# First rows moved between the weight loads of one stage, and a new engine order in the last attention of a four-layer block

### What does this kernel compute?

```python
# layer L2
y = Z + summary
mu = jnp.mean(y, axis=-1, keepdims=True)
var = jnp.mean((y - mu) ** 2, axis=-1, keepdims=True)
Z2 = (y - mu) / jnp.sqrt(var + LN_EPS) * gamma + beta
...
gate = _mx_linear(x2d, gate_w)          # both operands rounded in blocks of 32
up = _mx_linear(x2d, up_w)
h = jax.nn.silu(gate) * up
out = _mx_linear(h, down_w)
# layer L3, attention: D = 512, NH = 16 heads of 32
q = rms_norm(linear(x, q_w, q_b), norm_q_w).reshape(B, L, NH, HD)
k = rms_norm(linear(ctx_txt, k_w, k_b), norm_k_w).reshape(B, -1, NH, HD)
v = linear(ctx_txt, v_w, v_b).reshape(B, -1, NH, HD)
k_img = rms_norm(linear(ctx_img, k_img_w, k_img_b), norm_k_img_w).reshape(B, -1, NH, HD)
v_img = linear(ctx_img, v_img_w, v_img_b).reshape(B, -1, NH, HD)
out = (attention(q, k, v) + attention(q, k_img, v_img)).reshape(B, L, DIM)
return linear(out, o_w, o_b)
```

### What does the change do?

In stage_L2 SyncE issues five loads, then the moves of sequences 0 and 1, four loads, the move of sequence 2, the other seven loads, and the other moves. In stage_L3_attention the order of the ring and of all four engines is changed: a projection's four steps are split around the transposes of a group's heads, the outputs of a group come later, the turning of the next x earlier, and copies, inverses and exponentials are split to follow. What is computed stays the same.

```diff
--- before.py
+++ after.py
@@ -3206,12 +3206,23 @@
 
             @program.sync
             def _(sp):
-                for t in range(FC):
-                    sp.dma_start(whole[:, t * 3:(t + 1) * 3, :].rearrange("p n d -> p (n d)"), k.rounded[t]) \
-                        .then_inc(unit_in[t * PARTS // FC], 16)
-                for i in range(B):
+                def load(lo, hi):
+                    for t in range(lo, hi):
+                        sp.dma_start(whole[:, t * 3:(t + 1) * 3, :].rearrange("p n d -> p (n d)"), k.rounded[t]) \
+                            .then_inc(unit_in[t * PARTS // FC], 16)
+
+                def move(i):
                     sp.wait_ge(res_made, i + 1)
                     into_tiles(k, sp, rt, i, arrived)
+
+                load(0, 5)
+                move(0)
+                move(1)
+                load(5, 9)
+                move(2)
+                load(9, FC)
+                for i in range(3, B):
+                    move(i)
                 for dst, src in zip([third.last, *early.kv, third.ctx[:]], weights):
                     sp.dma_start(dst, src).then_inc(third_in, 16)
                 for i in range(NT):
@@ -3617,15 +3628,14 @@
             n, more = b + 1, b + 1 < B
             for g in range(G):
                 if more:
-                    order += [[("k", n, 0)], [("k", n, 2)], [("q", n)], [("v", n, 2)]][g]
+                    order += [[("k", n, 0), ("x", n)], [("k", n, 2)], [("v", n, 0)], []][g]
                 elif g == 0:
                     order += [("o", b - 1)]
-                order += [("t", b, GH * g + j) for j in range(GH)]
-                if more:
-                    order += [[("x", n), ("k", n, 1)], [("v", n, 0)],
-                              [("v", n, 1)] + [("kT", n, fb) for fb in range(KC)] + [("qT", n)], []][g]
-                if b > 0 and more and g == 3:
-                    order += [("o", b - 1)]
+                heads = [("t", b, GH * g + j) for j in range(GH)]
+                beside = [[("k", n, 1)], [("q", n)], [("v", n, 1)], [("o", b - 1)] if b > 0 else []][g] if more else []
+                order += heads[0:2] + beside + heads[2:4]
+                if more and g == 2:
+                    order += [("kT", n, fb) for fb in range(KC)] + [("qT", n), ("v", n, 2)]
         order += [("o", B - 1), ("x0",)]
         R = Ring(k, "a3_ring", [k.bank[4], k.bank[5], k.bank[7]], order)
         head = lambda b, g, j: (b * G + g) * GH + j
@@ -3700,27 +3710,28 @@
             @block.tensor
             def _(pe):
 
-                def product(bank, m, columns, w, signal):
-                    for kc in range(KC):
+                def product(bank, m, columns, w, signal, lo=0, hi=KC):
+                    for kc in range(lo, hi):
                         mm = nc.tensor.matmul(bank[0:m, :], columns[:, kc], w[:, kc, :], start=(kc == 0), stop=(kc == KC - 1))
-                    return mm.then_inc(signal, 1)
+                    if hi == KC:
+                        mm.then_inc(signal, 1)
 
                 def turn_rows(bank, t, signal):
                     for kc in range(KC):
                         mm = nc.tensor.transpose(bank[:, kc * S:(kc + 1) * S], t[:, kc * P:(kc + 1) * P], k.ident[0:S, 0:S])
                     mm.then_inc(signal, 1)
 
-                def keys(b, c):
+                def keys(b, c, *share):
                     if b > 0:
                         pe.wait_ge(c_in[c], 16 * b)
                     pe.wait_ge(*R.free("k", b, c))
                     lo, m = KEYS[c]
-                    product(R.bank("k", b, c), m, cx[:, :, lo:lo + m], wks[part(c)], R.fills("k", b, c))
-
-                def values(b, c):
+                    product(R.bank("k", b, c), m, cx[:, :, lo:lo + m], wks[part(c)], R.fills("k", b, c), *share)
+
+                def values(b, c, *share):
                     pe.wait_ge(*R.free("v", b, c))
                     lo, m = KEYS[c]
-                    product(R.bank("v", b, c), m, cx[:, :, lo:lo + m], wvs[part(c)], R.fills("v", b, c))
+                    product(R.bank("v", b, c), m, cx[:, :, lo:lo + m], wvs[part(c)], R.fills("v", b, c), *share)
 
                 def last_image_keys():
 
@@ -3732,12 +3743,12 @@
                     pe.wait_ge(*R.free("x", b))
                     turn_rows(R.bank("x", b), xn, R.fills("x", b))
 
-                def queries(b):
+                def queries(b, *share):
                     if b == 0:
                         pe.wait_ge(w_in, 9 * 16)
                     pe.wait_ge(*R.empty("x", b))
                     pe.wait_ge(*R.free("q", b))
-                    product(R.bank("q", b), S, xnT, wqs, R.fills("q", b))
+                    product(R.bank("q", b), S, xnT, wqs, R.fills("q", b), *share)
 
                 def turn_keys(b):
                     pe.wait_ge(k_made, b + 1)
@@ -3765,8 +3776,8 @@
                         nc.tensor.matmul(s_bank[j][0:S, 0:T], qT[lane, g, :], kT[lane, g, :], start=True, stop=True) \
                             .then_inc(scored, 1)
 
-                def turn_heads(b, g):
-                    for j in range(GH):
+                def turn_heads(b, g, heads=range(GH)):
+                    for j in heads:
                         h = GH * g + j
                         if (b, g) == (B - 1, G - 1) and j >= 2:
                             pe.wait_ge(last_normed, j - 1)
@@ -3803,10 +3814,20 @@
                         mm = nc.tensor.transpose(R.bank("x0")[:, kc * P:(kc + 1) * P], x0[:, kc * P:(kc + 1) * P], k.ident[:])
                     mm.then_inc(R.fills("x0"), 1)
 
-                def project_out(b):
+                def project_out(b, *share):
                     pe.wait_ge(oT_made, b + 1)
                     pe.wait_ge(*R.free("o", b))
-                    product(R.bank("o", b), S, oT, wos, R.fills("o", b))
+                    product(R.bank("o", b), S, oT, wos, R.fills("o", b), *share)
+
+                def turn_heads_beside(b, g, share, behind=1):
+
+                    turn_heads(b, g, [0, 1])
+                    share(0, 2)
+                    turn_heads(b, g, [2])
+                    share(2, KC - behind)
+                    turn_heads(b, g, [3])
+                    if behind:
+                        share(KC - behind, KC)
 
                 last_image_keys()
                 for c in range(2):
@@ -3823,32 +3844,33 @@
                     n = b + 1
                     scores(b, 1)
                     keys(n, 0)
-                    turn_heads(b, 0)
+                    if b > 0:
+                        outputs(b - 1, 3)
                     turn_x(n)
-                    keys(n, 1)
-                    outputs(b, 0)
+                    turn_heads_beside(b, 0, lambda *share: keys(n, 1, *share))
 
                     scores(b, 2)
                     keys(n, 2)
-                    turn_heads(b, 1)
+                    outputs(b, 0)
+                    turn_heads_beside(b, 1, lambda *share: queries(n, *share))
+
+                    scores(b, 3)
                     values(n, 0)
                     outputs(b, 1)
-
-                    scores(b, 3)
-                    queries(n)
-                    turn_heads(b, 2)
-                    values(n, 1)
-                    outputs(b, 2)
+                    turn_heads_beside(b, 2, lambda *share: values(n, 1, *share), 0)
                     turn_keys(n)
                     turn_queries(n)
-                    values(n, 2)
+                    values(n, 2, 0, 2)
 
                     scores(n, 0)
-                    turn_heads(b, 3)
+                    values(n, 2, 2, KC)
+                    outputs(b, 2)
                     if b > 0:
-                        project_out(b - 1)
-                    outputs(b, 3)
+                        turn_heads_beside(b, 3, lambda *share: project_out(b - 1, *share))
+                    else:
+                        turn_heads(b, 3)
                 scores(B - 1, 1)
+                outputs(B - 2, 3)
                 project_out(B - 2)
                 scores(B - 1, 2)
                 turn_heads(B - 1, 0)
@@ -3920,14 +3942,16 @@
                     dve.wait_ge(qsq, b + 1)
                     dve.tensor_scalar(qss[:], qss[:], 1.0 / D, EPS, ALU.mult, ALU.add).then_inc(msq, 1)
 
-                def scale_keys(b):
+                def scale_keys(b, chunks=range(3)):
                     dve.wait_ge(powed, b * 2 + 1)
-                    for c, (lo, m) in enumerate(KEYS):
+                    for c in chunks:
+                        m = KEYS[c][1]
                         ins = dve.scalar_tensor_tensor(ks[0:m, c, :], ks[0:m, c, :], kr[0:m, c:c + 1],
                                                        nkb[part(c)][0:m, :], ALU.mult, ALU.mult)
                         if c < 2:
                             step(ins)
-                    ins.then_inc(k_made, 1)
+                        else:
+                            ins.then_inc(k_made, 1)
 
                 def scale_queries(b):
```

(119 more changed lines are left out.)

### What does the profiler show before the change?

How to read it: one execution, slowest core, us unless ns; L and a number is a source line. 1 busy time by engine, 2 the same in 40 slices (tenths; PEclk the granted TensorE clock), 3 DMA queues, 4 the chain that set the end, 5 groups by cost and what they waited for, 6 DMA issues and landing times. The chain is left out here.

```text
span 2366.9 us, 29039 instructions
## 1 busy us (share of the span) xinstructions
PE 2210.2 (93%) x9817; PEld 1164.3 (49%) x9817; DVE 1341.8 (57%) x3425; ACT 780.8 (33%) x2033; POOL 790.6 (33%) x783
## 2 busy tenths in 40 slices
PE   8999999998999999899997999499998899998899
PEld 4455455555445655555554454144443444444454
DVE  5554344214415847467866467596752555556787
ACT  1134344313102212355554221111110456556333
POOL 3665445312402403443322433210000556657000
PEclk9999999998999999899996899699999899999899
DMA  7024400004348865422104512402002211211000
GB/s 203 1 84 151 164 21 13 1 0 132 111 155 292 293 224 192 120 63 74 60 21 136 213 61 93 194 7 100 5 9 78 67 49 53 58 35 52 13 14 15
DMA packets 102105, 214.78 MB, mean 91 GB/s; under 512 B 19588, under 2 KB 40484, under 8 KB 100040
## 3 DMA queue, kind: packets, MB, share of 16 engines
q1 hardware_dynamic: 94536, 195.61, 24.5%
q0 software_dynamic: 7424, 17.32, 2.5%
HBM read 156.75 MB, written 51.18 MB: 88 GB/s over the span
## 5 line engine op out<-in xcount | busy, mean ns | idle before, releaser
L4087 POOL TENSOR_SCALAR a_p<-a_p,a_li 100x257 f32<-100x257 f32 x252 | 188.5, 766 | 110.8 <-DVE a_li L3950 110.8
L638 POOL TENSOR_SCALAR a_shared<-a_shared,a_li 128x361 f32<-128x361 f32 x104 | 131.8, 1267 | 182.1 <-DVE a_li L545 182.1
L3705 PE MATMUL bank<-l_early,a_ctx 128*128 128x512 f32 (+1 forms) x384 | 179.8, 614 | 0.0
L3255 PE MATMUL bank<-l_weights,l_xT 128*128 128x512 f32 x384 | 171.6, 601 | 0.7 <-ACTq L3502 0.7
L3255 PEld LDWEIGHTS bank<-l_weights,l_xT 128*128 128x128 f32 x384 | 73.8, 193 | 94.2 <-issue 93.0
L2738 POOL TENSOR_TENSOR e_v<-e_triple,e_inv 128x768 f32<-128x768 f32 x18 | 36.6, 2032 | 224.4 <-DVE e_inv L2705 224.4
L3705 PEld LDWEIGHTS bank<-l_early,a_ctx 128*128 128x128 f32 (+1 forms) x384 | 68.8, 188 | 84.8 <-issue 84.8
L317 PE MATMUL bank<-a_wk,a_ctx 128*128 128x512 f32 (+1 forms) x192 | 95.1, 615 | 9.3 <-DMA a_wk<-in_L_xattn_Wk 5.8
L696 ACT ACTIVATE a_shared<-a_shared,a_nm 128x361 f32<-128x361 f32 x104 | 62.1, 597 | 99.6 <-DVE a_nm L539 99.6
L2816 PE MATMUL bank<-f_h,s_w 128*128 128x400 f32 x256 | 93.6, 521 | 0.0
L3511 ACT ACTIVATE l_sg<-bank 128x512 f32<-128x512 f32 x25 | 14.9, 598 | 230.0 <-PE bank L3255 220.4
(11 more groups left out here) (483 smaller groups left out, 4729.5 us busy)
## 6 DMA issues: line engine op xcount, KB each, us to landing
slots_x<-zero SPq DMA_DIRECT2D x4, 4096.0 KB, 27.0
l_weights<-rounded SPq DMA_DIRECT2D x16, 768.0 KB, 7.1
s_whole<-in_L_ffn_w SPq DMA_DIRECT2D x24, 512.0 KB, 3.8
e_wg<-in_L_ffn_w_gate SPq DMA_DIRECT2D x16, 704.0 KB, 7.0
e_wu<-in_L_ffn_w_up SPq DMA_DIRECT2D x16, 704.0 KB, 8.4
e_wd<-in_L_ffn_w_down SPq DMA_DIRECT2D x16, 512.0 KB, 4.3
e_xg<-slots_x SPq DMA_DIRECT2D x16, 512.0 KB, 5.7
slots_y<-e_y SPq DMA_DIRECT2D x32, 256.0 KB, 4.8
```

The lines of the kernel that those rows point to most:

```text
L638: pool.tensor_scalar(p[s % NP], p[s % NP], li[:, b % 2, h:h + 1], None, ALU.mult).then_inc(normed, 1)
L3255: mm = nc.tensor.matmul(banks[u % 2][:], xT[i % 2][:, kc, :], w[:, kc, j, :], start=(kc == 0), stop=(kc == KC - 1))
L3705: mm = nc.tensor.matmul(bank[0:m, :], columns[:, kc], w[:, kc, :], start=(kc == 0), stop=(kc == KC - 1))
L4087: pool.tensor_scalar(p[g % 2][j][:, lo:hi], p[g % 2][j][:, lo:hi], li[:, h, i:i + 1], None, ALU.mult) \
```

### What were the times without the change?

| | us |
|---|---|
| time before, median of 3 (2353.25 to 2358.1) | 2353.78 |
| the profiled execution's own time, and its span | 2368.71, 2366.9 |
| TensorE busy over the span | 2210.2 (93%) |
| stretch 1480 to 1700 (start of L2's feed-forward): TensorE, VectorE busy | 187.43, 155.80 of 220 |
| stretch 1700 to 1780: TensorE busy | 78.39 of 80 |
| stretch 1920 to 2100 (L3 attention): TensorE busy | 172.09 of 180 |
| the same stretch: VectorE, ScalarE, GpSimd busy | 105.24, 105.42, 109.54 |

### What was expected?

TensorE was taken to set the end in both places; 2353.8 us less 16 for the rows and 7 for the attention gave 2331 us, 8 times in 10 between 2323 and 2342.

### Did it help?

Change in run time: -1.3%.

The kernel takes 2324.48 us (median of 4 runs, 2321.01 to 2328.23) against 2354.95 us before, timed beside it: ratio 0.9869, 95% interval 0.985 to 0.9889, so 30.5 us less, and between 26 and 35 us by the interval. The forecast was 2331 us, 23 us less.

A forecast was written before the change was run, and what follows sets the result against it.

The forecast's parts named there:

- 16 from the rows: Second layer's feed-forward: with five loads ahead of the first tile's rows instead of 16, the whole 16 us wait goes.
- 7 from the attention: Last attention: 11.2 us of bank waits removed over seven sequences, some 4 us of new waits added; term -7 us.
- nothing would be given back: Second layer's feed-forward: held-back loads end near 1512, weights are wanted 17 us after TensorE's start of 1502; no cost.
- The removed bank waits: Last attention, heads' transposes: waits of 5.5 us for key banks, 2.9 query bank, 2.8 GpSimd's products; 11.2 in all.
- the new ones: Last attention: small new waits from a value bank, first products after short transposes and one late projection, some 4 us together.
- The value bank that has one head as cover: Last attention: bank turned over after one head, ScalarE copy of 0.59 us against 0.4 us of cover; a small new wait.
- the late projection of the last sequence: Last attention: one late projection was expected to add a small new wait, within the 4 us of new waits.
- The waits expected of products behind short transposes: Last attention: first products after short transposes were expected to wait, within the 4 us of new waits.

### Why was the prediction right, and which term was too small?

**The main cause.** The kernel became 30.5 us faster (ratio 0.9869, 0.985 to 0.9889). The larger part is L2: the first tile's rows no longer stand in SyncE's DMA queue behind eleven of the 16 weight loads of 768 KB. With this alone the kernel became 15.2 us faster (0.9915 to 0.9948 of the old time). The smaller part is the attention's order, which took away bank waits and one halt of TensorE: alone it gave 11.5 us (0.993 to 0.9963). The forecast was 23 us less, 16 from the rows and 7 from the attention. The result came out 6.6 us under it and only 1.5 us above the low end of the stated range: nothing in the forecast stood for the missed term below, and it was the width of the range that held it.

**The rows in L2, forecast at 16 us, was right in size and mechanism.** The reading was: VectorE waits 16.75 us for rows whose source was ready long before, it has no other work left, and TensorE stands still for 31.85 us behind it. In the new kernel that wait is gone, TensorE's gap is 15.53 us, and the way from the stage's first copy to the first transposes fell from 45.35 to 28.50 us. That the bytes ahead in the queue are the cause is shown by putting twelve loads ahead instead of five: then the rows were late by 9.28 us again and 7.5 of the 16.85 us remained, where four loads fewer than in the old kernel, at 1.86 us each, let expect 7 to 8. The Trainium skill says in "DMA: Bandwidth & Descriptors", section "Queues, rings and completion order", that SyncE's DMAs share one ring on each DMA engine and that each engine consumes its descriptors in ring order; by that rule a small move waits for the large loads before it, and the 9.28 us behind twelve loads and none behind five agree.

**That nothing would be given back was right too.** The loads held back could have come late, or TensorE could have met another limit. From the first transposes to the attention the two traces take 288.34 and 288.50 us. The reason was to be read from the page before: behind the gap TensorE was busy almost without a break, so a shift of its start is a shift of its end. The forecast had the five loads through 8 us after the stage's opening copy, since it took them to begin 1.5 us ahead of that copy. In fact they begin behind it and are through after 11 us, still 1 us before the first sequence's rows are ready, so the slip cost nothing; the loads held back are through after 41 to 42 us, where 39 were forecast.

**The removed bank waits were right, and the new ones were put about 1 us too low.** The forecast took 11.2 us of waits away (key banks 5.5, query bank 2.9, GpSimd 2.8), and put 4 us of new ones against them. Of the old ones 0.4 us is left. The value bank that has one head as cover costs 0.50 us a sequence, and the late projection of the last sequence 1.06, as foreseen. Behind it TensorE waits 2.25 us for that projection's bank, which VectorE frees after adding it to the residual; at the same place the old kernel waited 1.74 us for a head's copy, so 0.5 us of this is new, and it was not foreseen. The waits expected of products behind short transposes did not come. In all the new waits were 5.1 us and not 4. A sequence in the middle takes 42.71 us instead of 44.24, and the last part is 1.6 us longer.

**The term that was missed is the passage from sequence 0 to sequence 1, and it makes the attention's sum too small: 7 us were forecast, 11.5 were measured.** The passage is the stretch from sequence 1's key transposes to sequence 2's. The prediction listed only the waits that recur in each sequence. In the old kernel TensorE had, at this one passage, 1.3 us of idle time and scores that took 3.86 us instead of 0.87, and then a key product of 6.39 us instead of 3.68 at half the clock. The view of waits shows 1.3 us of this; the rest is inside the durations of matmuls. The cause is VectorE's order: it copied four heads before it took the maxima of the next scores, so that the exponentials came late, and only at this passage no output projection of 3.65 us lies between to cover it. With the one exchange of maxima and copies at this passage in the old kernel it took 42.30 us instead of 47.08 and the clock stayed at 1.00. In the new attention alone, with the loads as before, it took 40.44 us; the 6.6 us saved there are 5.1 more than in a later sequence. What did not cause it is the split of the last value product, my first theory: with the product whole and copied early the passage took 41.06 us.

**Why the products are cut was not seen in the prediction.** It treated the new order as work laid between a bank's users. With the new order of users but uncut products a sequence took 44.18 us, as long as the old one's 44.24. The cut lets VectorE copy the heads while the product still runs, so that the copy of the product itself isn't queued behind them; the cuts cost some 0.3 us and save 1.8 us of waits in a sequence.

**What the traces add up to, and what stays open.** The old and the new trace differ by 16.8 us in the attention, more than the timed 11.5 us. Part of this is the clock behind the gap that opens the stage: its first product group took 8.3 to 8.4 us in five of the nine profiled executions and 9.9 to 10.0 in four, with old and new orders in both sets. A long group also makes the stretch between the key transposes of sequences 0 and 1 longer by 1.2 us (43.65 us instead of 42.46 in the old order, 42.30 instead of 41.15 in the new), so it costs 2.8 to 3.2 us in all. Compared like with like the new order saves 13.9 us (396.00 to 382.08, long group) or 13.5 us (392.77 to 379.23, short group), and both lie within the 9 to 16 us of the timed comparison. With the 16.85 us of L2 that makes 30.4 to 30.8 us, and 30.5 were timed. The Trainium skill, in "TensorE: Matmul & The Clock Gate", section "Part 1: The HAM clock gate", says that the length of the slow stretch at a kernel's start differs from run to run of one kernel; this stage's start is no kernel's start, but the slow stretch behind its gap differed likewise, with a granted clock of 0.50 in the group's first 5 us in the old trace and 0.68 in the new. What stays open is how much of the passage's gain is paid in each execution: the half clock behind the halt was seen in both profiled executions of the old order there, and no timed comparison isolates it. Some 3 us of the 13.9 are in no list of waits and outside the passage's halt: 0.28 us in each later sequence and 1 us between the key transposes of sequences 0 and 1 are among them, and no run takes them apart.

### What carries over to other kernels?

Look in each stage's first gap for a small transfer that was ready early and lands late: if it shares a queue with large loads that are wanted later, put it between them, and count by the bytes ahead how many may stay in front. Where engines pass banks round, follow the engine that frees them: the order of its copies and reductions decides, and a product cut in pieces is useful when it lets that engine finish its other copies before the product ends. Read not only the recurring waits but the odd repetition, and compare each group's duration with its usual one, since a wait between the pieces of a matmul group stands in its duration and not in the list of waits.

### What did the runs show of the hardware that I had not expected?

How short a halt can be followed by half clock. Behind the halt of 4.3 us at the passage (1.3 us idle, scores 3.0 us too long) the granted clock was 0.50 and 0.55 over the 5 us viewed in the two executions of the old order, and the next key product took 6.39 and 6.15 us instead of 3.68. Behind a halt of 3.6 us at the same place, in the run with the value product whole and ScalarE's copy late, it was 0.50 too, with a key product of 5.53 us. Behind halts of 2.4 us (idle 1.71 and 0.68 us) and of 1.9 us (1.05 us idle, scores 0.89 us too long) it stayed at 1.00. But the length of the halt does not settle it: in the run with the late copy, idle times of 1.6 to 1.7 us ahead of the output projection were followed by half clock once (0.72 over 5 us, a half product of 3.56 us instead of 1.93) and not in the five later sequences. So a part of what the passage lost, up to the 2.7 us of the slow product, may be paid or not from one execution to the next. Of the 4.8 us that the exchange of maxima and copies gave there, 1.9 us are halt and 2.7 us clock.
